# Expert stages in straight code: the router as moving operand, rings of eight, second weights read in place

## The edit

The loops of the expert stages are written out in straight code, so that waits are for constants. In the first part the router becomes the weights that TensorE holds: one product per block gives logits of 8 rows by 512 tokens, which ScalarE copies to SBUF and TensorE turns back with four small transposes. The row numbers are written once, as integers, and the indirect DMAs read their columns directly. The rings of gathered and of finished rows have eight places; a gather is issued eight tiles ahead, a scatter two tiles behind. VectorE no longer copies the second weights: TensorE reads them, as moving operand, in place at an address made from the expert number in a register, and loads four numbers at a time, as VectorE does for the first weights.

```diff
-                        for c in range(TB):
-                            last = pe.matmul(ps[:, 2 + u, c * E:(c + 1) * E], xtp[:, u, c * P:(c + 1) * P], router[:], start=True, stop=True)
+                        pe.matmul(ps[0:E, 2 + i % 2, :], router[:], xtp[:, i % 2, :], start=True, stop=True).then_inc(lgt_done, 1)
+
+                    def turn_logits(i):
+                        pe.wait_ge(lgt_ready, i + 3)
                         pe.wait_ge(lg_kept, i + 1)
                         for c in range(TB):
+                            last = pe.transpose(ps[:, 4 + i % 2, c * E:(c + 1) * E], lgt[:, i % 2, c * P:(c + 1) * P], k.ident[0:E, 0:E])
                         last.then_inc(lg_done, 1)
...
+                    def keep_router(i):
+                        act.wait_ge(lgt_done, i + 1 + 2)
+                        act.wait_ge(lg_done, i + 1)
+                        act.activation(lgt[:, i % 2, :], ps[0:E, 2 + i % 2, :], ACT.Copy).then_inc(lgt_ready, 1)
...
+        def experts_of(engine, m):
+
+            return nc.values_load_multi_w_load_instructions(expert[0:1, m:m + AT_ONCE], engines=(engine,), min_val=0, max_val=E - 1)[1]
+
+        def of_expert(w, e, a, b):
+
+            return w[:, bass.ds(e, 1), a:b].rearrange("p a f -> p (a f)")
...
-                def gather(m, r):
-                    pool.wait_ge(idx_ready, m + 1)
-                    pool.sem_inc(gate, 1)
-                    pool.indirect_dma_start(xg[:, r, :], None, n_dram[:, :], bass.IndirectOffsetOnAxis(g_idx[:, r:r + 1], 0)).then_inc(gathered[r], 16)
+                def gather(m):
+                    if m >= RG:
+                        pool.wait_ge(turned, m - RG + 1)
+                    pool.indirect_dma_start(xg[:, m % RG, :], None, n_dram[:, :], bass.IndirectOffsetOnAxis(g_idx[:, m:m + 1], 0)).then_inc(gathered[m % RG], 16)
...
-                    pool.sem_inc(gate, 1)
-                    pool.indirect_dma_start(y_dram[:, :], bass.IndirectOffsetOnAxis(s_idx[:, r:r + 1], 0), yt[:, r, :], None).then_inc(scattered[r], 16)
+                    pool.indirect_dma_start(y_dram[:, :], bass.IndirectOffsetOnAxis(s_idx[:, m:m + 1], 0), yt[:, m % RY, :], None).then_inc(scattered[m % RY], 16)
+
+                for m in range(RG):
+                    gather(m)
+                for m in range(WORK + 2):
+                    if m + RG < WORK:
+                        gather(m + RG)
+                    if m >= 2:
+                        scatter(m - 2)
...
-                    dve.tensor_copy(w2e[:, s, :], w2[:, bass.ds(e, 1), :].rearrange("p a f -> p (a f)")).then_inc(w2_ready, 1)
-                    dve.wait_ge(turned, m + 1)
-                    dve.tensor_copy(g_idx[:, r:r + 1], gather_row[:, bass.ds(m + R, 1)]).then_inc(idx_ready, 1)
...
+                es = ()
+                for m in range(WORK):
+                    if m % AT_ONCE == 0:
+                        es = es[-2:] + experts_of(dve.engine, m)
+                    at = m % AT_ONCE + (2 if m >= AT_ONCE else 0)
+                    take_w1(m, es[at])
+                    if m >= 2:
+                        finish(m - 2, es[at - 2])
...
+                def downs(m, e):
+                    pe.wait_ge(gelu, (m + 1) * NF)
+                    if m >= 2:
+                        pe.wait_ge(y_ready, m - 1)
                     for c in range(NF):
-                        last = pe.matmul(ps[:, 4 + s, 0:D], hid[:, s, c * P:(c + 1) * P], w2e[:, s, c * D:(c + 1) * D],
+                        last = pe.matmul(ps[:, 4 + m % 2, 0:D], hid[:, m % 2, c * P:(c + 1) * P], of_expert(w2, e, c * D, (c + 1) * D),
                                          start=c == 0, stop=c == NF - 1)
                     last.then_inc(down, 1)
...
+                turn(0)
+                for m in range(WORK):
+                    if m % AT_ONCE == 1:
+                        es = experts_of(pe.engine, m - 1)
+                    ups(m)
+                    if m + 1 < WORK:
+                        turn(m + 1)
+                    if m > 0:
+                        downs(m - 1, es[(m - 1) % AT_ONCE])
+                downs(WORK - 1, es[(WORK - 1) % AT_ONCE])
```

More of the change, by code:

```diff
@@ L1346, in stage_expert_ffn @@
     W1N, W2N = F + NF, NF * D + D
-    R = 4
+    RG, RY = 8, 8
     n_rows = n_dram.rearrange("(t p) f -> p t f", p=P)
@@ L1352, in stage_expert_ffn @@
         w1, w2 = weights.w1, weights.w2
-        gather_row, scatter_row = sb("gather_row", [P, ROWS + R]), sb("scatter_row", [P, ROWS])
+        g_idx, s_idx = sb("g_idx", [P, ROWS], mybir.dt.uint32), sb("s_idx", [P, ROWS], mybir.dt.uint32)
         expert = sb("expert", [P, ROWS], I32)
@@ L1361, in stage_expert_ffn @@
             xn, xtp = psb("xn", [P, NB, TB, D]), psb("xtp", [P, 2, BLOCK])
+            lgt = psb("lgt", [E, 2, BLOCK])
             em8, lg, tmp, cum, oh = (psb(n, [P, T, E]) for n in ("em8", "lg", "tmp", "cum", "oh"))
@@ L1368, in stage_expert_ffn @@
             past = psb("past", [P, ROWS, E])
+            gather_row, scatter_row = psb("gather_row", [P, ROWS]), psb("scatter_row", [P, ROWS])
             OG, OR = 8, 2
@@ L1372, in stage_expert_ffn @@
             hi_bf, lo_bf = psb("hi_bf", [P, T], BF16), psb("lo_bf", [P, T], BF16)
-            (router_in, w_in, var_ready, std_ready, dve_step, xn_scaled, xn_ready, turned, xtp_ready, lg_done, lg_kept, oh_ready, ranks,
+            (router_in, w_in, var_ready, std_ready, dve_step, xn_scaled, xn_ready, turned, xtp_ready, lgt_done, lgt_ready, lg_done, lg_kept, oh_ready, ranks,
              rows_ready, lanes_ready, laned, tiled, inverted, gate) = k.sems(
-                part, name, "router_in w_in var_ready std_ready dve_step xn_scaled xn_ready turned xtp_ready lg_done lg_kept oh_ready ranks "
+                part, name, "router_in w_in var_ready std_ready dve_step xn_scaled xn_ready turned xtp_ready lgt_done lgt_ready lg_done lg_kept oh_ready ranks "
                 "rows_ready lanes_ready laned tiled inverted gate")
@@ L1404, in _ @@
                     step(dve.memset(zeros[:], 0.0))
-                    step(dve.memset(gather_row[:, ROWS:], 0.0))
                     def keep_logits(i, u):
                         dve.wait_ge(lg_done, i + 3)
-                        dve.tensor_tensor(lg[:, bass.ds(i * TB, TB), :], ps[:, 2 + u, 0:TB * E].rearrange("p (t e) -> p t e", e=E),
+                        dve.tensor_tensor(lg[:, i * TB:(i + 1) * TB, :], ps[:, 4 + u, 0:TB * E].rearrange("p (t e) -> p t e", e=E),
                                           rb[:].rearrange("p (a e) -> p a e", a=1).broadcast_to([P, TB, E]), ALU.add).then_inc(lg_kept, 1)
@@ L1415, in _ @@
                     dve.wait_ge(w_in, len(loads) * 16)
[L1416 to L1424, removed]
+                    for i in range(NB, NBLK):
+                        dve.wait_ge(turned, i - NB + 1 + 2)
+                        dve.wait_ge(n_stored[i % NB], i // NB * 16)
+                        normalise_block(k, dve, xn[:, i % NB, :, :], i, xn_scaled, xn_ready, i)
+                        keep_logits(i - NB, i % 2)
+                    for i in range(NBLK - NB, NBLK):
+                        keep_logits(i, i % 2)
                     step(dve.tensor_copy(row_bf[:], row_no[:]))
@@ L1486, in _ @@
                     step(dve.scalar_tensor_tensor(out=scatter_row[:], in0=gather_row[:, 0:ROWS], scalar=0.0, in1=trash_row[:], op0=ALU.is_equal, op1=ALU.mult))
-                    step(dve.scalar_tensor_tensor(out=scatter_row[:], in0=scatter_row[:], scalar=-1.0, in1=gather_row[:, 0:ROWS], op0=ALU.add, op1=ALU.add))
-                    step(dve.tensor_scalar(gather_row[:, 0:ROWS], gather_row[:, 0:ROWS], -1.0, 0.0, ALU.add, ALU.max))
+                    step(dve.tensor_scalar(g_idx[:], gather_row[:], -1.0, 0.0, ALU.add, ALU.max))
+                    step(dve.scalar_tensor_tensor(out=s_idx[:], in0=scatter_row[:], scalar=-1.0, in1=gather_row[:], op0=ALU.add, op1=ALU.add))
                 @block.scalar
@@ L1493, in _ @@
                     act.sem_inc(xtp_ready, 2)
[L1494 to L1499, removed]
+                    act.sem_inc(lgt_ready, 2)
+                    def keep_router(i):
+                        act.wait_ge(lgt_done, i + 1 + 2)
+                        act.wait_ge(lg_done, i + 1)
+                        act.activation(lgt[:, i % 2, :], ps[0:E, 2 + i % 2, :], ACT.Copy).then_inc(lgt_ready, 1)
+                    for i in range(NBLK):
+                        act.wait_ge(turned, i + 3)
+                        act.wait_ge(lgt_done, i + 1)
+                        act.activation(xtp[:, i % 2, :], ps[:, i % 2, :], ACT.Copy).then_inc(xtp_ready, 1)
+                        if i > 0:
+                            keep_router(i - 1)
+                    keep_router(NBLK - 1)
                     for i in range(T // OG):
@@ L1515, in _, with turn_block @@
                     pe.sem_inc(turned, 2)
+                    pe.sem_inc(lgt_done, 2)
                     pe.sem_inc(lg_done, 2)
                     pe.wait_ge(router_in, 16)
```

(129 more changed lines are left out.)

## What the kernel has to compute

```python
def _L1_ffn_ref(x, router_w, router_b, W1, b1, W2, b2):
    B, L, D, F, E = (2, 128, 128, 512, 8)          # the kernel has 8192 tokens
    xf = x.reshape(b * l, d)
    logits = xf @ router_w + router_b
    top1 = jnp.argmax(logits, axis=-1)
    h = jax.nn.gelu(jnp.einsum('td,edf->etf', xf, W1) + b1[:, None, :], approximate=False)
    y_all = jnp.einsum('etf,efd->etd', h, W2) + b2[:, None, :]
    onehot = jax.nn.one_hot(top1, E, dtype=x.dtype)
    return jnp.einsum('te,etd->td', onehot, y_all)
...
    x = x + _L0_attn_ref(_layernorm(x, axis=-1), ...)
    x = x + 0.5 * _L0_ffn_ref(_layernorm(x, axis=-1), ...)
    x = x + 0.5 * _L1_ffn_ref(_layernorm(x, axis=-1), ...)
    x = x + _L1_attn_ref(_layernorm(x, axis=-1), ...)
    x = x + 0.5 * _L1_ffn_ref(_layernorm(x, axis=-1), ...)
```

## Where the time went without the edit

| | us |
|---|---|
| time before, median of 3 runs (2263.73 to 2266.45) | 2264.67 |
| the profiled execution's own time | 2267.13 |
| its span | 2265.1 |
| TensorE busy over the span | 1792.9 (79%) |
| VectorE busy | 1427.8 (63%) |
| GpSimd busy | 969.4 (43%) |
| ScalarE busy | 963.5 (43%) |
| mean granted TensorE clock, share of full speed | 0.893 |

### Its profile

One profiled execution on the slowest core, in us unless ns is written; L12 is line 12 of the kernel. 1 busy time (PEld: TensorE's weight loads), 2 busy tenths in 40 slices (PEclk: granted clock), 3 DMA queues, 4 the chain that ended last, 5 costly groups with the idle time before them and its releaser, 6 DMA issues. The chain is left out here.

```text
span 2265.1 us, 33254 instructions
## 1 busy us (share of the span) xinstructions
PE 1792.9 (79%) x8608; PEld 1165.1 (51%) x8608; DVE 1427.8 (63%) x3030; ACT 963.5 (43%) x2116; POOL 969.4 (43%) x714
## 2 busy tenths in 40 slices
PE   4999957888887668869999848883659999838883
PEld 3666623333333235546666737773526566737772
DVE  5555369999999937775554574555754545674553
ACT  2333265565655337753332115552434334315551
POOL 0433338888888622113333027773011110037772
PEclk9999959999999989988999759997769999759997
DMA  3422224444434400015333201113000000201115
GB/s 103 105 63 68 60 92 141 138 140 138 132 131 149 139 16 1 0 38 141 76 76 76 70 13 45 50 49 96 17 1 1 1 0 0 74 11 47 50 49 168
DMA packets 106946, 156.54 MB, mean 69 GB/s; under 512 B 20108, under 2 KB 65256, under 8 KB 106872
## 3 DMA queue, kind: packets, MB, share of 16 engines
q1 hardware_dynamic: 87672, 127.90, 19.9%
q0 software_dynamic: 10608, 23.50, 3.8%
q10 hardware_dynamic: 8592, 4.26, 0.6%
HBM read 132.67 MB, written 22.94 MB: 69 GB/s over the span
## 5 line engine op out<-in xcount | busy, mean ns | idle before, releaser
L829 POOL TENSOR_TENSOR scan_dec<-scan_dec,scan_c_all 128x1024 f32<-128x1024 f32 x128 | 300.9, 2359 | 92.2 <-DVE scan_dec L687 92.2
L687 DVE TENSOR_TENSOR_SCAN scan_dec<-scan_dec,ps 128x1024 f32<-128x1024 f32 x128 | 292.8, 2287 | 13.2
L890 PE MATMUL ps<-scan_dec,ident 128*128 128x512 f32 x512 | 253.5, 623 | 1.1 <-ACT Y L785 1.1
L680 DVE TENSOR_TENSOR ps<-scan_dtu,ps 128x1024 f32<-128x1024 f32 x128 | 157.4, 1230 | 24.6 <-PE ps L877 11.4
L781 ACT ACTIVATE scan_dec<-scan_dt,scan_a_neg 128x1024 f32<-128x1024 f32 x128 | 144.8, 1143 | 52.5 <-PE ps L890 41.8
L877 PE MATMUL ps<-scan_bc,scan_sel 128*128 128x512 bf16 x256 | 83.5, 410 | 102.7 <-DVE ps L680 100.1
L274 POOL TENSOR_TENSOR ffn_a_hid<-ffn_a_prod,ffn_a_coef 128x512 f32<-128x512 f32 x64 | 82.5, 1304 | 186.8 <-DMA ffn_a_coef<-expert_rows 101.8
L1993 POOL TENSOR_TENSOR attn_tp<-attn_powers,attn_feats 128x1280 f32 x14 | 32.6, 2331 | 285.9 <-PE ps L2129 285.9
L890 PEld LDWEIGHTS ps<-scan_dec,ident 128*128 128x128 f32 x512 | 101.2, 199 | 94.9 <-issue 72.6
L274 POOL TENSOR_TENSOR ffn_b_hid<-ffn_b_prod,ffn_b_coef 128x512 f32<-128x512 f32 x64 | 82.6, 1308 | 149.9 <-DVE ffn_b_prod L343 85.3
L397 ACT ACTIVATE ffn_b_silu<-ps 128x512 f32<-128x512 f32 x80 | 47.8, 597 | 155.4 <-PE ps L451 155.4
(11 more groups left out here) (463 smaller groups left out, 4439.1 us busy)
## 6 DMA issues: line engine op xcount, KB each, us to landing
scan_c_all<-normalised_rows SPq DMA_DIRECT2D x128, 512.0 KB, 3.7
ffn_a_coef<-expert_rows SPq DMA_DIRECT2D x32, 512.0 KB, 7.9
ffn_b_coef<-expert_rows SPq DMA_DIRECT2D x32, 512.0 KB, 7.9
normalised_rows<-ffn_c_xn SPq DMA_DIRECT2D x16, 256.0 KB, 2.3
ffn_c_y_in<-expert_rows SPq DMA_DIRECT2D x16, 256.0 KB, 2.9
normalised_rows<-ffn_d_xn SPq DMA_DIRECT2D x16, 256.0 KB, 2.3
ffn_d_y_in<-expert_rows SPq DMA_DIRECT2D x16, 256.0 KB, 5.2
out_x<-X ACTq DMA_DIRECT2D x16, 256.0 KB, 5.5
```

The source lines that it names most:

```text
L680: dve.tensor_tensor(two(2), dtu[:, u, :], two(0), ALU.mult).then_inc(inc_done, 1)
L687: dve.tensor_tensor_scan(out=dec[:, n % RS, :], data0=dec[:, n % RS, :], data1=two(2), initial=0.0, op0=ALU.mult, op1=ALU.add).then_inc(sc ...
L829: pool.tensor_tensor(dec[:, n % RS, :], dec[:, n % RS, :], c_all[:, n % CB, :], ALU.mult).then_inc(out_done, 1)
L890: last = pe.matmul(ps[:, 4 + h, :], k.ident[:], dec[:, n % RS, h * BLOCK:(h + 1) * BLOCK], start=n == 0, stop=n == N - 1)
```

## Timing with the edit

The edit saved 1.6% of the run time.

The kernel takes 2226.64 us (median of 4 runs, 2223.05 to 2232.53), 0.9835 of the time before (95% interval 0.9812 to 0.9857): 1.65% faster. A fourth run of the kernel before, 2263.74 us, is in that ratio; the median of the four is 2264.20 us. The span of the profiled execution fell by 39.3 us, from 2265.1 to 2225.8. The page opens with

What follows compares the result with a forecast made beforehand. GpSimd's gathers and scatters were taken to bound the tiles, TensorE at clock 0.50 the router blocks. Savings of 12 us and 8 us in each of two stages made 40 us: 2225 us, range 2182 to 2262.

Steps and rivals of the forecast that it cites:

- both parts of the sum: Per expert stage, 12 us off the tiles and 8 us off the router blocks, 40 us over the two stages.
- its last 2 us: Tiles: the part of the 12 us per stage above 10 us of waits, from a slightly shorter gap between GpSimd's operations.
- GpSimd sets the pace: Tiles: GpSimd's gathers and scatters take 2.6 us per tile, with TensorE close behind at 2.38 us.
- lookahead closes the waits at the start and end: Tiles: gathering eight ahead mostly closes GpSimd's 10 us of waits at the start and end.
- Taking VectorE's copies away buys nothing by itself: Tiles: VectorE's second-weight and index copies lie off the path, so removing them alone gains nothing.
- If the gap shrinks without the extra semaphore instruction: Tiles: GpSimd's issue gap of 0.3 us might shrink a little, after which TensorE's pace comes next.
- The loads of the expert numbers: Tiles: loading expert numbers in fours costs TensorE 0.1 us per tile, which still fits under 2.6 us.
- The router: Router blocks: 2.4 us per block falls to 1.9 us if the long product raises TensorE's clock; 8 us off per stage.
- The strongest objection: Router clock stays at 0.50, 42 us more; loads of 0.37 us make TensorE pace tiles: 2307 us; slower given 0.14.

## Afterwards

### Why the prediction was right

The measured 2226.64 us stands beside a forecast of 2225 us, and both parts of the sum came out near their size: 12 us per stage forecast for the tiles, 13.7 and 12.4 us measured; 8 us for the router blocks, 7.5 and 6.6 us measured. That 12 was so near is in part luck, as its last 2 us were to come from shorter gaps and came from elsewhere.

**The main cause.** In the tiles of the two expert stages GpSimd issues one indirect gather and one indirect scatter per tile, and sets the pace at about 2.6 us. The change left that pace nearly as it was and took away GpSimd's waits for other engines, 9.7 us of idle time in one stage and 9.0 us in the other, 0.4 us of each ahead of the first gather; its operations also took 4.4 and 3.8 us less, 1.0 us of it one gather fewer. From the first gather to the last scatter 195.7 fell to 182.0 us in one stage and 195.3 to 182.9 us in the other, 26.1 us together. In the router blocks one product with 512 moving columns took the place of four with 8, TensorE's granted clock rose from 0.50 to 1.00, and the blocks fell from 36.3 to 28.8 and 29.7 us, 14.1 us together.

**That GpSimd sets the pace** was right. The changed kernel's 142 gathers and scatters, 140.0 us, and the 141 gaps of 0.30 us between them make 182.3 of the 183.0 us from the first to the end of the last. With the gathers given to SyncE's queue as plain loads of rows in order the kernel took 2194.56 us in its one run, and the tiles came every 2.23 us. The Trainium skill, page "Perfetto Trace Analysis", section "DMA Instruction — SWDGE (GPSIMD)", says that such an instruction's profiled end is when GpSimd has written the descriptors, not when the data has moved. The trace agrees: the first gather ends at 1351.7 us, and TensorE's transposition of its rows, which waited for that DMA, starts at 1353.3.

**That lookahead closes the waits at the start and end** was right, with 10 us of waits forecast and idle time down by 9.7 and 9.0 us. Before, after its first five gathers GpSimd stood still until the first tile was finished:

```profile
1363.88 0.95 POOL L1586 DMA_INDIRECT ffn_c_xg<-normalised_rows,ffn_c_g_idx  x1 [0.30 <-issue]
1369.76 1.00 POOL L1591 DMA_INDIRECT expert_rows<-ffn_c_yt,ffn_c_s_idx  x1 [4.94 <-DVE ffn_c_g_idx L1624]
...
1513.99 0.99 POOL L1591 DMA_INDIRECT expert_rows<-ffn_c_yt,ffn_c_s_idx  x1 [1.93 <-DVE ffn_c_g_idx L1624]
...
1550.51 0.99 POOL L1591 DMA_INDIRECT expert_rows<-ffn_c_yt,ffn_c_s_idx  x1 [1.54 <-DVE ffn_c_yt L1612]
1552.91 0.97 POOL L1591 DMA_INDIRECT expert_rows<-ffn_c_yt,ffn_c_s_idx  x1 [1.41 <-DVE ffn_c_yt L1612]
```

The first long wait names VectorE's copy of a row number, the last thing VectorE did before it; in the program the scatter waits for the finished rows, which VectorE wrote from 1368.64 to 1368.92 us. Beyond the gaps of 0.30 us the first tile and the end cost 7.0 us; the forecast put all 10 us there, but 1.6 us are one wait in the middle.

After, eleven gathers precede the first scatter, and the tile is done in time:

```profile
1363.39 0.94 POOL L1596 DMA_INDIRECT ffn_c_xg<-normalised_rows,ffn_c_g_idx  x1 [0.30 <-issue]
1364.64 1.00 POOL L1600 DMA_INDIRECT expert_rows<-ffn_c_yt,ffn_c_s_idx  x1 [0.30 <-issue]
1365.94 1.03 POOL L1596 DMA_INDIRECT ffn_c_xg<-normalised_rows,ffn_c_g_idx  x1 [0.30 <-issue]
```

The forecast named the eight gathers ahead. That is enough, but it is not the only way: with rings of four and scatters two tiles behind, 1.7 and 1.6 us of waits came back; with rings of eight and scatters right behind the gathers, none; with rings of four and scatters right behind, 7.8 and 9.3 us, and the kernel took 2243.06 us, 0.9876 of the time before. Either kind of lookahead takes GpSimd past the first tile's latency and leaves it finished rows at the end.

**"Taking VectorE's copies away buys nothing by itself"** was the step that failed, by a small amount. With the copies of the second weights put back alone, GpSimd's idle time stayed at 47.1 us but its operations took 144.0 instead of 140.0 us (144.1 instead of 140.9 in the second stage), and the tiles 3.9 and 3.2 us longer; the kernel took 2232.36 us. A copy off the path still slowed the engine on the path, by 4.0/71 = 0.056 us and 3.2/71 = 0.045 us for each copy of about 0.49 us. The Trainium skill, page "SBUF — State Buffer", section "SBUF: two separate sides", says that GpSimd can't write descriptors while a fast VectorE copy holds the port they share. The direction agrees; the example there, under "A bandwidth-pool intuition that's wrong (but worth ruling out)", a DMA of 620 ns that takes 3100 ns beside a copy, is far above the 0.056 us here.

**"If the gap shrinks without the extra semaphore instruction"** did not happen: the gap before a transfer is 0.30 us with the loop and the semaphore instruction and without them. The gain that it was to bring, the 2 us above the 10 us of waits, came from one gather fewer (the forecast's 142 operations were 143 in the kernel before, 1.3 us with its gap) and from operations that were 3.4 and 2.8 us shorter, about what came back when the copies were put back.

**The loads of the expert numbers** were forecast at 0.1 us per tile on TensorE. Where TensorE sets the pace (plain loads for gathers), the tile on which it loads four numbers took 0.51 us longer, 0.13 us per tile. What the forecast left out is VectorE's own load: it delays the copy of the first weights and TensorE behind it by 0.75 us per four tiles, 0.19 us per tile. Under GpSimd's 2.6 us both are hidden. That these are the loads is read from where the long steps fall; no run took the loads away.

**The router** was forecast at 1.9 us per block and 8 us per stage; the steady blocks start 1.88 us apart, and the stages gained 7.5 and 6.6 us. Around the start of the blocks the stretches of the kernel before read (busy time of PE, PEld, DVE, ACT and POOL, then the granted clock):

```profile
1266.00:1271.00 5.00, 1.48 (x14) 1.28 (x12) 2.93 (x11) 1.50 (x2) 0.00 (x0) 1.00 0.02 1
1271.00:1275.00 4.00, 0.00 (x0) 0.00 (x0) 3.16 (x11) 0.04 (x1) 0.00 (x0) 0.68 0.52 118
1275.00:1313.00 38.00, 37.12 (x181) 36.75 (x181) 23.30 (x45) 9.43 (x16) 0.00 (x0) 0.50 0.39 110
```

The clock was 1.00, then 0.68 with TensorE idle, then 0.50 although TensorE was busy for 37.12 of 38 us. With the new product it rose from 0.50 to 1.00 within the first blocks, and the weight loads fell from 36.75 of 38 us to 6.66 of 15 us in the steady blocks. What of this raised the clock, more moving columns or fewer weight loads, stays open: no run parts the two. With the old products put back alone, in straight code, the clock was 0.50 again, the blocks took 36.3 and 36.4 us, and the kernel 2242.41 us. That the new blocks would have been slower than the old at 0.50 is worked out, not shown: 1.07 us for the product at the upper clock is 2.1 us at the lower, and the first four transpositions took 1.09 us at 0.50, together 3.2 us against 2.4 us for a whole old block.

**The strongest objection**, a clock that stays down and loads that make TensorE the pace, 2307 us, did not come true in either half: the clock rose, and the loads stayed hidden under GpSimd's pace.

### What to carry to other kernels

Look in the stage's own stretch for an engine whose operations and fixed gaps add up to the wall clock, here an engine that was busy for only 43% of the whole span; in these tiles fewer or shorter operations there and closed waits were what changed the time. Work on another engine that lies off the path can still lengthen those operations, here by 4.0 and 3.2 us. Give its queue enough independent work to outlast the first tile's latency; here a deeper ring did it fully, and a later place for the dependent half nearly so. Where TensorE was full but at the lower clock, a product that streams 512 columns was the faster form, although its result has to be turned back.

### What was not expected of the hardware

- The gap of 0.30 us between GpSimd's indirect operations did not depend on a loop, on register waits or on a semaphore instruction between them.
- VectorE's copies lengthened GpSimd's indirect operations, by 0.045 to 0.056 us for each copy of 0.49 us.
- TensorE read the moving weights at a register address as fast as at a fixed one: 278 ns per record against 285 in the kernel before and 275 with the copies put back. The price, as read from where the long steps fall, is in the loading of the numbers, 0.51 us for four on TensorE, and 0.75 us through VectorE.
- TensorE stayed at a granted clock of 0.50 for 38 us while busy for 98% of them, with products of 8 columns, transpositions of 128 and a weight load for each.
